# Chunk 0's shared result copied out of the accumulator; its gate, mix and third layer spread over steps 2 to 10 of chunk 1

**Profile.** The page is one execution under the profiler, slowest core; times in us unless marked ns, Lnnn a source line. Parts: engine busy times, 40 slices in busy tenths (PEclk is TensorE's granted clock), DMA queues, the critical chain, the costliest instruction groups (busy, mean ns, idle before and its releaser), DMA issues.

```text
span 408.9 us, 5028 instructions
## 1 busy us (share of the span) xinstructions
PE 394.1 (96%) x1720; PEld 319.9 (78%) x1720; DVE 202.4 (49%) x319; ACT 173.8 (43%) x259; POOL 106.4 (26%) x76
## 2 busy tenths in 40 slices
PE   7899999999697999999999999999999999999996
PEld 5577877887586888888888888888888888888784
DVE  2565776277686533426542323366543333357522
ACT  3467664352241342364332333455422333465442
POOL 0337469108999680220200000400200000000000
PEclk8599999999898999999999999999999999999999
DMA  5857332002442210000100000000100000000101
GB/s 181 303 205 241 114 99 73 24 0 57 125 128 77 64 27 1 2 1 0 53 0 0 2 0 0 2 1 2 51 0 0 0 0 0 0 0 0 51 0 51
DMA packets 10594, 19.78 MB, mean 48 GB/s; under 512 B 3792, under 2 KB 5072, under 8 KB 10576
## 3 DMA queue, kind: packets, MB, share of 16 engines
q1 hardware_dynamic: 10432, 19.02, 14.4%
q10 hardware_dynamic: 144, 0.52, 0.4%
HBM read 17.45 MB, written 2.10 MB: 48 GB/s over the span
## 4 chain that ended last, share of the span: by engine, by line
PE 81%; DVE 6%; SPq 6%; ACT 3%; issue 2%; DMA 1%; DVEq 0%; ACTq 0%
PE ps L353 27%; PE ps L354 26%; PE ps L357 26%; SPq L211 1%; SPq L234 1%; DVE hid L741 1%; SPq L224 1%; DVE gate_t L769 1%; ACT eh L591 1%; SPq L235 1%; DVE z L708 1%; DMA raw<-l_e 1%; ACT hh L630 1%; DVE x2l L813 1%; PE ps L394 1%
## 5 line engine op out<-in xcount | busy, mean ns | idle before, releaser
L741 DVE TENSOR_TENSOR hid<-ps,hid 128x512 f32<-128x512 f32 x64 | 44.1, 690 | 92.5 <-PE ps L357 83.1
L630 ACT ACTIVATE hh<-hid 128x512 fp32r<-128x512 f32 x64 | 40.5, 632 | 104.0 <-DVE hid L741 104.0
L743 DVE TENSOR_TENSOR hl<-hid,hh 128x512 fp32r<-128x512 f32 x64 | 54.1, 846 | 44.7 <-ACT hh L630 44.7
L626 ACT ACTIVATE hid<-ps 128x512 f32<-128x512 f32 x64 | 38.1, 596 | 61.8 <-PE ps L357 61.7
L826 DVE TENSOR_TENSOR hl<-hid,hh 128x512 fp32r<-128x512 f32 x32 | 23.1, 721 | 37.9 <-ACT hh L660 37.9
L353 PE MATMUL ps<-x1h,eh 128*128 128x512 f32 x96 | 38.3, 399 | 0.0
L354 PE MATMUL ps<-x1h,el 128*128 128x512 f32 x96 | 38.1, 397 | 0.0
L357 PE MATMUL ps<-x1l,eh 128*128 128x512 f32 x96 | 37.9, 395 | 0.0
L353 PE MATMUL ps<-x1h,sh 128*128 128x512 f32 x96 | 37.3, 389 | 0.0
L354 PE MATMUL ps<-x1h,sl 128*128 128x512 f32 x96 | 37.3, 389 | 0.0
L357 PE MATMUL ps<-x1l,sh 128*128 128x512 f32 x96 | 37.3, 389 | 0.0
(11 more groups left out here) (114 smaller groups left out, 783.7 us busy)
## 6 DMA issues: line engine op xcount, KB each, us to landing
raw<-l_e SPq DMA_DIRECT2D x16, 384.0 KB, 3.2
raw<-l_s SPq DMA_DIRECT2D x8, 384.0 KB, 3.4
z<-x_tok SPq DMA_DIRECT2D x4, 512.0 KB, 5.4
out<-xs SPq DMA_DIRECT2D x8, 256.0 KB, 2.1
raw<-l_w SPq DMA_DIRECT2D x8, 224.0 KB, 2.5
xs<-x SPq DMA_DIRECT2D x3, 512.0 KB, 5.0
xs<-x ACTq DMA_DIRECT2D x1, 512.0 KB, 3.2
g0s<-g SPq DMA_DIRECT2D x1, 512.0 KB, 4.1
```

What stands on the lines that cost most here:

```text
L626: act.activation(hid[:, s % 2], up[s % 2][:, 0], ACT.Gelu_apprx_tanh).then_inc(l1_gelu, 1)
L630: act.activation(hh[:, slot(i, s)], hid[:, s % 2], ACT.Copy).then_inc(l1_hi, 1)
L741: dve.tensor_tensor(hid[:, s % 2], up[s % 2][:, 1], hid[:, s % 2], ALU.mult).then_inc(l1_mul, 1)
L743: dve.tensor_tensor(hl[:, slot(i, s)], hid[:, s % 2], hh[:, slot(i, s)].bitcast(F32), ALU.subtract).then_inc(l1_split, 1)
```

**Timings so far.**

- time, median of 3 runs: 409.31 us (409.31 to 410.74)
- span of the profiled execution: 408.9 us
- TensorE (PE) busy: 394.1 us, 96%
- VectorE (DVE) busy: 202.4 us, 49%
- ScalarE (ACT) busy: 173.8 us, 43%
- GpSimd (POOL) busy: 106.4 us, 26%
- chunk 0's last down product ends: 99.5 us
- VectorE's gate input, L761 to the last L769: 99.55 to 105.35 us
- ScalarE's exponent L645 with its table load and the next GELU's: 112.09 to 114.89 us
- granted TensorE clock in 104-108, 108-112 us: 0.84, 0.73
- granted TensorE clock in 124-128, 128-132 us: 0.90, 0.67
- GpSimd busy in 116-120, 120-124, 124-128, 128-132 us: 3.83 us in each

**Task.**

```python
x = x + L0(x)                                  # adapter and layer norm
# L1: both halves are  (gelu(x @ wi0) * (x @ wi1)) @ wo, 256 -> 1024 -> 256
share_out  = ffn(x, sWi0, sWi1, sWo)
expert_out = ffn(x, Wi0[type], Wi1[type], Wo[type])
gate_in = concatenate([expert_out[:, 0], share_out[:, 0]], axis=-1)
weights = softmax(relu(gate_in @ g0) @ g1, axis=-1)
x = x + expert_out * weights[:, 0] + share_out * weights[:, 1]
x = x + (einsum('bnh,boh->bno', x, W[subject]) + b[subject])   # L2, 256 -> 256
x = x + concatenate([h @ W2 + b2, h @ We[subject] + be[subject]])  # L3, h = gelu(x @ W1 + b1)
```

**Change tried.** Chunk 0's shared result is copied by ScalarE from `acc_b` to a new tensor `s_out` at step 1 of chunk 1, and gate and mix read it there. The gate's small matmuls of chunk 0 write banks 6 and 7 instead of 4 and 5. TensorE's order in chunk 1 becomes the common one: each step has one up and one down product. VectorE's gate input is cut into two parts (steps 2 and 3), the ReLU rows go to step 5, the logits' maximum and difference to step 6, the rest of the softmax with the first two mixing passes to step 7, the other two passes to step 8. Layer 2 goes from step 5 to step 9, and what follows it from 5 and 6 to 9 and 10.

```diff
 LAG = 2
-L2_STEP = 5
+GATE_STEP = 5
+L2_STEP = NF + 1
...
-        gate_r_ps0, gate_l_ps0 = ps[:, 4, 0:KB], ps[:, 5, 0:2]
+        gate_r_ps0, gate_l_ps0 = ps[:, 6, 0:KB], ps[:, 7, 0:2]
...
                 if is_chunk(i, 1) and s == 0:
-                    pe.wait_ge(gate_dif, 1)
+                    pe.wait_ge(e_saved, 1)
...
             def layer1_second():
-                down = 0
                 for s in range(S1):
                     l1_up(1, s, 0)
-                    if s == 0:
-                        for last in range(S1 - LAG, S1):
-                            l1_dn(0, last)
-                    elif s == 1:
+                    if s == GATE_STEP:
                         gate_hidden(0)
-                    elif s == 2:
+                    if s == GATE_STEP + 1:
                         gate_out(0)
+                    if s < LAG:
+                        l1_dn(0, S1 - LAG + s)
                     else:
-                        for _ in range(min(2, s - LAG + 1 - down)):
-                            l1_dn(1, down)
-                            down += 1
+                        l1_dn(1, s - LAG)
                     if s == L2_STEP:
                         layer2(0)
...
+            def save_shared(i):
+                act.wait_ge(l1_down, S1 * i + S1)
+                act.activation(s_out[:], acc_b, ACT.Copy).then_inc(s_saved, 1)
...
-            WOVEN_L2 = {2: gate_exponent, L2_STEP + 1: x3_upper}
+            WOVEN_L2 = {LAG - 1: save_shared, GATE_STEP + 1: gate_exponent, L2_STEP + 1: x3_upper}
...
-                for k in range(1, 2 * KB):
+                gate_products(i, 1, KB)
+
+            def gate_products(i, first, end):
+
+                for k in range(first, end):
                     dve.wait_ge(gate_part, 2 * KB * gates(i) + k)
                     dve.scalar_tensor_tensor(gate_t[:], g0s[:, k], gate_in[:, k:k + 1], gate_t[:],
                                              ALU.mult, ALU.add).then_inc(gate_part, 1)
...
+            def mix_rest(i):
+                mix_whole(i)
+                mix_lower(i)
...
-            WOVEN_L2 = {0: gate_input, 1: gate_relu, 2: mix_upper, 3: mix_whole, 4: mix_lower,
-                        L2_STEP: l2_finish, L2_STEP + 1: x3_lower}
+            WOVEN_L2 = {LAG: gate_input, LAG + 1: gate_products_rest, GATE_STEP: gate_relu, GATE_STEP + 1: gate_shift,
+                        GATE_STEP + 2: mix_upper, GATE_STEP + 3: mix_rest, L2_STEP: l2_finish, L2_STEP + 1: x3_lower}
```

More of the change, by code:

```diff
@@ L108, in build @@
         hh, hl = (sb(f"h{n}", [P, RING, T], F32R) for n in "hl")
-        with nc.sbuf_tensor("e_out", [P, KB, T], F32) as e_out:
+        with nc.sbuf_tensor("e_out", [P, KB, T], F32) as e_out, nc.sbuf_tensor("s_out", [P, KB, T], F32) as s_out:
             pass
@@ L173, in build @@
         l1_hi, l1_split, l1_down = (sem("l1_" + n) for n in ("hi", "split", "down"))
-        e_saved = sem("e_saved")
+        e_saved, s_saved = sem("e_saved"), sem("s_saved")
         l3_up, l3_gelu, l3_hi, l3_split, l3_down = (sem("l3_" + n) for n in ("up", "gelu", "hi", "split", "down"))
@@ L483, in gate_hidden @@
                     to = gate_r_ps0
+                    pe.wait_ge(s_saved, 1)
                     pe.wait_ge(l0_x1, KB * NC)
@@ L760, in gate_input @@
                 at = bass.ds(i, 1)
+                shared = acc_b
+                if is_chunk(i, 0):
+                    dve.wait_ge(s_saved, 1)
+                    shared = s_out
                 dve.tensor_copy(gcols[:, at, 0:KB], e_out[:, :, 0].rearrange("p (c k) -> p c k", c=1)).then_inc(gate_cols, 1)
-                dve.tensor_copy(gcols[:, at, KB:2 * KB], acc_b[:, :, 0].rearrange("p (c k) -> p c k", c=1)).then_inc(gate_cols, 1)
+                dve.tensor_copy(gcols[:, at, KB:2 * KB], shared[:, :, 0].rearrange("p (c k) -> p c k", c=1)).then_inc(gate_cols, 1)
                 dve.wait_ge(gate_cols, 2 * gates(i) + 2)
@@ L770, in gate_input, with gate_products_rest @@
                                              ALU.mult, ALU.add).then_inc(gate_part, 1)
+            def gate_products_rest(i):
+                gate_products(i, KB, 2 * KB)
             def gate_relu(i):
@@ L777, in gate_relu, with gate_shift @@
                 last.then_inc(gate_rows, 1)
-            def gate_weights(i):
+            def gate_shift(i):
                 dve.wait_ge(gate_logits, gates(i) + 1)
@@ L785, in gate_weights @@
                 dve.tensor_scalar(g_dif[:], logits, g_max, None, ALU.subtract).then_inc(gate_dif, 1)
+            def gate_weights(i):
                 dve.wait_ge(gate_exp, gates(i) + 1)
@@ L796, in mix_upper @@
                 if has_gate(i):
+                    if not is_chunk(i, 0):
+                        gate_shift(i)
                     gate_weights(i)
@@ L802, in mix_upper @@
                 dve.wait_ge(x2_part, i + 1)
-                dve.scalar_tensor_tensor(x2h[:], acc_b, g_w[:, 1:2], x1, ALU.mult, ALU.add).then_inc(x2_hi, 1)
+                shared = s_out[:] if is_chunk(i, 0) else acc_b
+                dve.scalar_tensor_tensor(x2h[:], shared, g_w[:, 1:2], x1, ALU.mult, ALU.add).then_inc(x2_hi, 1)
             def mix_whole(i):
@@ L807, in mix_whole @@
                 x1 = xs[:, bass.ds(i, 1)].rearrange("p c k t -> p (c k) t")
-                dve.scalar_tensor_tensor(x1, acc_b, g_w[:, 1:2], x1, ALU.mult, ALU.add).then_inc(x2_ready, 1)
+                shared = s_out[:] if is_chunk(i, 0) else acc_b
+                dve.scalar_tensor_tensor(x1, shared, g_w[:, 1:2], x1, ALU.mult, ALU.add).then_inc(x2_ready, 1)
                 l2_bias(i)
@@ L843, in layer3 @@
                         gate_input(i)
+                        gate_products_rest(i)
                     if j == LAG and has_gate(i):
```

**Estimate beforehand.** TensorE was taken to bound the kernel, busy 96% of the span. Stops and slow stretches lose 9.5 us before and 6.3 us after, a gain of about 3.1 us: 406.2 us, between 402.8 and 408.6.

**Effect.** The edit hardly moved the run time (+0.46%).

The changed kernel took 411.42 us (median of 5 runs, 411.30 to 412.52) against 409.8 us for the kernel before (5 runs, 409.31 to 410.74). The ratio is 1.0046, with a 95% interval of 1.0030 to 1.0063: the change made the kernel about 0.5% slower. The profiled execution has a span of 409.5 us where the one of before had 408.9 us. In the experiments, where the kernel before ran again on the same chip, its median was 409.65 us.

A forecast was written before the change was run, and what follows sets the result against it.

The forecast's parts named there:

- stops twice before the change: TensorE, chunk 1, before the change: 3.3 us for the gate's partial products, 2.2 us for the lower half layer 2 reads.
- The slow stretches: TensorE after each stop: some ten matmuls at 0.43 us instead of 0.23, about 2 us lost each time.
- The stop for the gate's products: TensorE's first stop, 3.3 us: removed, since the gate's products get three steps.
- The margin of 1.4 us: The gate's products are ready 1.4 us before TensorE wants them, the ReLU rows 0.4 us before.
- TensorE comes to layer 2 at 135.9 us: From 99.5 us, one up product and eight steps of 18 matmuls at 0.23 us, with the gate's.
- the seven steps' own work: VectorE, from its multiply of step 2: seven steps of 2.55 us, its 0.7 us wait for ScalarE included.
- the exponent with its tables: VectorE before the softmax: 2.1 us spent behind the exponent and its tables.
- 4.2 us of softmax and first mixing: VectorE after the exponent: 4.2 us, read from the profile before; not expected to shrink, as GpSimd stays busy.
- then 1.3 and 2.5 us of mixing: VectorE's last mixing before layer 2, now in one step, ending at about 140.1 us.
- The stop of 4.3 us before layer 2: TensorE waits about 4.3 us before layer 2 for VectorE's mixing, with one slow stretch of 2 us behind.
- The added copy out of the accumulator, on ScalarE, is hidden: ScalarE's new copy of the shared result out of the accumulator is hidden.
- The strongest way to the other side: VectorE's backlog passes 0.4 us, TensorE stops at gate's logits, stop before layer 2 passes 7 us: about 411.5 us.

**Why the prediction was wrong.**

Forecast were 406.2 us, a gain of 3.1 us, between 402.8 and 408.6. Measured were 411.42 us against 409.8, a loss of 1.6 us.

The main cause of the outcome: copying chunk 0's shared result out of the accumulator put both tensors that the two 128x1024 mixing passes read into SBUF, and there these passes wait for GpSimd, which is splitting the second expert's weights. They took 2.75 and 2.82 us instead of 1.28 and 1.27. The changed kernel with the passes reading the accumulator again, and nothing else undone, took 408.09 us and had passes of 1.28 and 1.27 us and a stop before layer 2 of 3.9 us instead of 7.3. The shared part of two tokens of chunk 0 was then overwritten by the gate's sums; no work was left out. The copy put alone into the kernel before took it from 409.65 to 414.64 us. With GpSimd's splits held back until layer 2 was done, the changed kernel took 402.91 us, with passes from SBUF of 1.3 us.

Point by point, the steps of the forecast:

- TensorE bounds the kernel and stops twice before the change, each time with a slow stretch behind (some ten matmuls at 0.43 us instead of 0.23): right. The stops are 3.3 and 2.2 us. The slow stretches were taken as 2 us each; the 12 matmuls after each stop show 1.7 and 1.8 us, so the loss before was 9.0 us, not 9.5.
- The stop for the gate's products goes: right, it is no longer among the waits. The margin of 1.4 us that was forecast was not there, though: VectorE ended the products at 117.15 us, and TensorE took them at 117.29. The gate input with its products took 6.4 us instead of the 5.8 taken over from before (108.11 to 111.44 and 114.03 to 117.07).
- TensorE comes to layer 2 at 135.9 us: right, it was 136.1 (the wait of 7.3 us ends at 143.43).
- VectorE's starting point (105.2 us forecast, 105.14 measured), the seven steps' own work (17.9 us forecast, 17.7 measured), and the exponent with its tables (2.1 and 2.2 us): right.
- The step that failed is the price of the mixing passes: "4.2 us of softmax and first mixing" and "then 1.3 and 2.5 us of mixing", with "GpSimd stays busy beside it, so these times should not shrink". The rows of before were taken over as if only GpSimd's being busy set them. Where the operand lies sets them too. The first group took 5.5 us (130.68 to 136.14), the second pass with the copy of layer 2's 128x2 bias 4.1 us instead of 1.3 (138.12 to 142.21), and the lower half, which now found the way free, 1.2 us instead of 2.5. With the 0.6 us of the gate input, and 0.4 us idle in step 6, that is 1.3 + 2.8 - 1.3 + 0.6 + 0.4 = 3.8 us; the other terms and rounding take back 0.3. The prediction's own terms add up to 139.9 us, not to the 140.1 us that it gives, and layer 2's input came at 143.4 us.
- The stop of 4.3 us before layer 2, worked out with passes of 1.3 us, was 7.3 us. With the passes back on the accumulator it was 3.9 us, so the price of the passes is the term that decided. That the rest came out so near is in part luck: the lower half took 1.2 us there instead of 2.5, and the gate input, the idle time in step 6 and the bias copy made up for it with 0.6, 0.4 and 0.3 us.
- The slow stretch of 2 us behind it: 2.0 us. With the passes back on the accumulator it was 2.9 us, though the stop was shorter.
- "The added copy out of the accumulator, on ScalarE, is hidden": the copy itself is, 1.03 us at 102.35 us, with ScalarE idle for 0.33 us before its next GELU. What it does to its readers on VectorE was not asked, and that is where the loss lies. The strongest way to the other side was seen as a stop at the gate's logits and a stop before layer 2 beyond 7 us: the second came, the first did not. Its figure, about 411.5 us, is close to the measured 411.42 us, but by luck: half of its mechanism did not occur.

By the traces the sum is 9.0 us lost before and 9.3 us after, where 9.5 and 6.3 were forecast; the stop before layer 2 is 3.0 of that. The medians differ by 1.6 us where the two profiled executions differ by 0.6 us in span. The last microsecond comes from the choice of the execution: by its span, the profiled one of the kernel before was the slowest of its five (410.74 us, 0.9 us above the median), and that of the changed kernel lies at its median. What the faster executions of the kernel before do otherwise was not traced and stays open.

**What to carry to other kernels.**

Before an operand of a VectorE instruction is moved from PSUM to SBUF, look at where its other tensor operand lies and at what GpSimd does at that time: with both in SBUF the instruction queues behind whole GpSimd instructions, here 1.5 us for each pass of 1.3 us. A duration read from the profile holds for the same operands in the same places, and only while what runs beside it stays. Where GpSimd prepares something that is needed much later, here at about 200 us for work done from 115 us on, try to hold it back until the critical stretch is over. Here the hold alone gained 1.8 us, the change alone lost 1.6 us, and the two together gained 6.7 us (409.65 to 402.91 us).

**What the runs showed of the hardware that was not expected.**

- A copy of 128x2 elements within SBUF waited as long as a large pass: the bias copy took 0.16 us with GpSimd idle, and 1.42 and 1.80 us beside its splits. The Trainium skill ("SBUF — State Buffer", section "Who interferes with whom") names copies among the operations that can take the shared pair of ports and says that the later of the two engines is blocked until the first is done; the end of this copy, 142.29 us, 0.02 us after GpSimd's instruction, agrees.
- The slow stretch behind a stop of TensorE didn't grow with the stop in these traces. After stops of 2.2, 3.3, 3.9, 4.6 and 7.3 us matmuls ran at 0.43 us, and 1.8, 1.7, 2.9, 2.4 and 2.0 us were lost over what full speed takes; after a stop of 0.7 us it was 0.2 us. After the same stop of 3.3 us, one kernel ran its first three matmuls at 0.34, 0.23 and 0.28 us before it slowed, and another was slow from the gate's four small matmuls on and lost 2.3 us behind them.
